# The first batch's convolutions on 32x32 tiles, and a new order of the later batches' jobs among the expert chunks

### What does this kernel compute?

```python
n = _ln_c(x)                              # over the channels of a pixel
value = dwconv(n, w_v, b_v, 1)            # depthwise 3x3, every pixel
query = dwconv(n, w_q, b_q, 1)
key   = dwconv(n, w_k, b_k, 2)            # every second pixel: 28x28 samples
off   = dwconv(n, w_off1, b_off1, 2)
offset = einsum('bhwc,pc->bhwp', gelu(layernorm(off)), w_off2)
pos = tanh(offset + ref)
v_sampled = grid_sample_bilinear(value, pos)
attn = einsum('bcm,bcn->bmn', query, key) * SCALE   # 12 heads a batch
out = einsum('bmn,bcn->bcm', attn, v_sampled)
x = x + einsum('bchw,oc->bohw', out, w_out)
t = to_tokens(x)
t = t + moe(_ln_t(t))     # top 2 of 4 experts, 96 -> 384 -> 96, exact gelu
```

### What does the change do?

In the first batch the queries (all three blocks) and the keys are convolved on TensorE by 32x32 diagonal tiles, like the values. The offsets' convolution stays on VectorE. Keys come out as plain channels by samples and are transposed from there; queries are put back into the quarter layout by 32-partition copies, shared by ScalarE and VectorE. The offsets' transposes stand before tap 7 of the values' second half, ScalarE empties them before that half, and a one-element Gelu stands ahead of the values. Fillers for TensorE (`keep_busy`) are added. Every entry of the four lists is new.

```diff
+OFF_BEFORE, OFFSETS_BEFORE, LONG_WAIT = 7, 4, 18
-KEYS_AHEAD = 8
-FIRST_KEYS = 4
 CHUNKS_AHEAD = [
...
-    dict(valT=(198, 198, 199, 199, 200, 200, 201), keyT=(204, 204), kv=(222, 226, 233, 233), mix=(233, 233, 234, 234),
-         y=(234, 234, 234, 234, 234, 234, 234, 234), x1T=(234, 234, 234, 234, 234, 234, 235),
-         x1c=(241, 241, 243, 243, 249, 249, 250), gateT=(249,)),
+    dict(valT=(190, 191, 192, 193, 193, 195, 195), keyT=(196, 198), kv=(220, 220, 220, 220), mix=(220, 220, 221, 221),
+         y=(221, 221, 222, 222, 223, 223, 223, 223), x1T=(222, 223, 223, 223, 223, 223, 223), x1c=(228, 230, 231, 232,
+         240, 252, 252), gateT=(236,)),
 ]
...
 SUMS_AHEAD = [(0, 0, 0, 0, 0, 0, 0, 0),
-              (15, 16, 17, 17, 18, 18, 19, 20),
-              (40, 41, 42, 42, 43, 43, 44, 44),
-              (67, 68, 69, 70, 70, 71, 71, 72)]
+              (14, 15, 16, 18, 20, 21, 21, 21),
+              (38, 39, 40, 41, 43, 43, 43, 43),
+              (66, 66, 66, 66, 66, 67, 67, 67)]
...
+            def tap_tiles(m, h, k, banks, before=lambda r: None):
+
+                dy, dx = k // 3 + h * (QH // 2), k % 3
+                for r in range(QUARTERS):
+                    before(r)
+                    rows = slice(r * CB, (r + 1) * CB)
+                    for i in range(BLOCKS):
+                        last = nc.tensor.matmul(banks[r][i * CB:(i + 1) * CB, 0:YPIX].rearrange("c (h w) -> c h w", w=W), small_diag[rows, m, i, k, :],
+                                                xpad[rows, i, dy:dy + QH // 2, dx:dx + W], start=(k == 0), stop=(k == TAPS - 1))
+                    if k == TAPS - 1:
+                        last.then_inc(query_full if m else plain_full, 1)
+
+            def plain_values(b):
...
+                for k in range(TAPS):
+                    tap_tiles(0, 0, k, plain_banks[0])
+                tap_tiles(0, 1, 0, plain_banks[1], emptied)
+                for k in range(1, TAPS):
+                    if k == OFF_BEFORE:
+                        to_samples(b, "offT", off, off_conv, 1)
+                    tap_tiles(0, 1, k, plain_banks[1])
+
+            def plain_keys(taps):
...
+                            last = nc.tensor.matmul(key_banks[r][i * CB:(i + 1) * CB, 0:QSAMP].rearrange("c (h w) -> c h w", w=WK), key_diag[rows, i, k, :],
+                                                    xpad[rows, i, k // 3:k // 3 + QH:2, k % 3:k % 3 + W:2], start=(k == 0), stop=(k == TAPS - 1))
...
             def first_rest(b, plan, chunks_to):
-                values_to_tokens(b)
-                keep_busy(5)
+                keep_busy(8)
+                values_to_tokens(b, lambda s: keep_busy(1 if s > 1 else 0))
                 off_to_channels(b)
-                keep_busy(2)
+                pe.wait_ge(key_ready, BLOCKS)
+                plain_keys(range(OFFSETS_BEFORE))
                 offsets(b)
+                plain_keys(range(OFFSETS_BEFORE, TAPS))
+                pe.wait_ge(small_ready, 2 * BLOCKS)
+                queries(0)
+                plain_key_to_samples(b)
                 x_to_tokens(b + 1, slots=range(EARLY_SLOTS))
-                pe.wait_ge(diag_ready, 2)
-                convolve(2)
-                to_samples(b, "keyT", key, key_conv, b + 1)
-                convolve(2)
+                queries(1)
                 x_to_tokens(b + 1, slots=range(EARLY_SLOTS, QT))
+                pe.wait_ge(query_by_act, 2)
+                keep_busy(LONG_WAIT)
                 key_values(b, range(QUARTERS))
                 mixes(b)
...
             def head(b):
                 x_to_tokens(b)
                 act.wait_ge(pad_zero, 1)
                 scaled(b)
                 padded(b)
+                act.wait_ge(ye_ready, FREE_OUTPUTS)
+                nc.scalar.activation(head_start[:, 0:1], head_start[:, 0:1], ACT.Gelu)
                 act.wait_ge(conv_in, 64)
-                plain_values()
+                plain_values(0)
                 off_to_samples(b)
+                plain_values(1)
...
+            def queries(h):
+
+                for r in (0, 1) if h == 0 else (0, 2, 3):
+                    dve.wait_ge(query_full, h * QUARTERS + r + 1)
+                    for i in range(BLOCKS):
+                        rows = slice(i * CB, (i + 1) * CB)
+                        last = v.tensor_scalar(query[r * CB:(r + 1) * CB, i, h * YPIX:(h + 1) * YPIX], query_banks[h][r][rows, 0:YPIX],
+                                               bias_of[rows, 1:2], None, ALU.add)
...
             def first_rest(b, turn):
-                for k in range(FIRST_KEYS, KEYS_AHEAD):
-                    key_tap(k)
                 raw_positions(b, no_turn)
                 positions(b, no_turn)
-                for k in range(KEYS_AHEAD, TAPS):
-                    key_tap(k)
-                for k in range(TAPS):
-                    query_tap(b, k)
-                sample(b, no_turn)
+                queries(0)
+                sample(b, no_turn, lambda q: queries(1) if q == 2 else None)
                 mask_kv(b, no_turn)
```

More of the change, by code:

```diff
@@ L71, in act_jobs @@
     order = jobs(0, "xT", NG) + jobs(0, "pad", 2 * BLOCKS) + jobs(0, "offT", 2) + jobs(0, "valT", QT) + jobs(0, "offc", 2)
-    order += jobs(1, "xT", NG)[:EARLY_SLOTS] + jobs(0, "keyT", 2) + jobs(1, "xT", NG)[EARLY_SLOTS:] + jobs(0, "mix", QUARTERS) + jobs(0, "x1T", NG) + jobs(1, "pad", 2 * BLOCKS)
+    order += jobs(0, "keyT", 2) + jobs(1, "xT", NG) + jobs(0, "mix", QUARTERS) + jobs(0, "x1T", NG) + jobs(1, "pad", 2 * BLOCKS)
     order += jobs(0, "gateT", 1) + jobs(1, "offT", 2) + jobs(1, "offc", 2)
@@ new lines @@
+    dict(valT=(115, 116, 116, 117, 118, 119, 119), xT=(120, 123, 123, 123, 123, 124, 124), keyT=(131, 134), pad=(143,
+         144, 144, 145, 145, 145), kv=(145, 145, 145, 145), mix=(145, 145, 145, 145), y=(145, 145, 145, 145, 145, 145,
+         145, 145), x1T=(145, 145, 145, 145, 145, 145, 146), offT=(147, 148), x1c=(150, 151, 154, 155, 158, 158, 159),
+         gateT=(158,), offc=(166, 166), offs=(168,)),
+    dict(valT=(190, 191, 192, 193, 193, 195, 195), keyT=(196, 198), kv=(220, 220, 220, 220), mix=(220, 220, 221, 221),
+         y=(221, 221, 222, 222, 223, 223, 223, 223), x1T=(222, 223, 223, 223, 223, 223, 223), x1c=(228, 230, 231, 232,
+         240, 252, 252), gateT=(236,)),
@@ L144 @@
-    dict(valT=(198, 198, 199, 199, 200, 200, 201), keyT=(204, 204), mix=(233, 233, 234, 234),
-         x1T=(234, 234, 234, 234, 234, 234, 235), x1n=(239, 241, 243), x1c=(241, 242, 245, 245, 249, 249, 250),
-         exp=(243,), gateT=(249,)),
+    dict(x1n=(0, 0, 0), x1c=(0, 0, 0, 2, 3, 4, 5), exp=(0,), gateT=(2,), offT=(11, 11), offc=(18, 18), tanh=(21,)),
+    dict(valT=(42, 43, 45, 45, 45, 46, 47), xT=(47, 50, 50, 50, 50, 51, 54), keyT=(55, 64), xn=(66, 68, 68), pad=(68,
+         68, 69, 69, 72, 72), mix=(72, 72, 72, 72), x1T=(72, 72, 72, 72, 72, 72, 73), offT=(74, 75), x1n=(76, 77, 80),
+         x1c=(77, 77, 81, 81, 83, 84, 85), exp=(79,), gateT=(83,), offc=(92, 92), tanh=(96,)),
@@ new lines @@
+    dict(valT=(115, 116, 117, 117, 118, 119, 119), xT=(120, 123, 123, 123, 123, 126, 126), keyT=(134, 134), xn=(141,
+         142, 143), pad=(144, 144, 144, 144, 145, 145), mix=(145, 145, 145, 145), x1T=(145, 145, 145, 145, 145, 146,
+         146), offT=(148, 148), x1n=(150, 152, 156), x1c=(151, 152, 157, 157, 158, 158, 159), exp=(154,),
+         gateT=(158,), offc=(167, 167), tanh=(169,)),
+    dict(valT=(191, 192, 192, 193, 194, 195, 195), keyT=(196, 198), mix=(220, 220, 221, 221), x1T=(223, 223, 223, 223,
+         223, 223, 223), x1n=(227, 230, 233), x1c=(228, 230, 233, 236, 245, 252, 252), exp=(231,), gateT=(240,)),
@@ L211, in build @@
         fold = sb("fold", [128, CB])
-        bias_of = sb("bias_of", [C, 2])
+        bias_of = sb("bias_of", [C, 3])
         ln_gb = sb("ln_gb", [C, 2])
@@ L331, in build @@
         plain_done = sem("plain_done")
-        conv_full = sem("conv_full")
-        conv_done = sem("conv_done")
+        key_ready = sem("key_ready")
+        key_full = sem("key_full")
+        key_done = sem("key_done")
+        query_full = sem("query_full")
+        query_by_act = sem("query_by_act")
+        query_by_dve = sem("query_by_dve")
         weights_split = sem("weights_split")
@@ L406, in dved @@
             return dve_job(b, name, g)[1]
-        first_convs = [(QUERY, i, h) for i in range(2) for h in range(2)]
         plain_banks = [(ph[0], ph[1], py[0], py[1]), (pd[0], pd[1], ph[0], ph[1])]
-        def dve_blocks(b):
-            return [2] if first(b) else range(BLOCKS)
+        key_banks = (ph[0], ph[1], pd[1], py[1])
+        query_banks = [(ph[0], ph[1], pd[1], py[1]), (py[0], pd[0], ph[0], ph[1])]
         flat = table.rearrange("r c -> (r c)")
@@ new lines, in plain_values, with emptied @@
+            def plain_values(b):
+                def emptied(r):
+                    if r >= 2:
+                        pe.wait_ge(plain_done, r - 1)
+                for k in range(TAPS):
```

(106 more changed lines are left out.)

37 lines of the change are left out of this document (10 added, 27 removed), and 24 rows, old and new, of the table OUTPUTS_AHEAD.

### Where does the old version spend its time?

The page is one execution under the profiler, slowest core; times in us unless marked ns, Lnnn a source line. Parts: engine busy times, 40 slices in busy tenths (PEclk is TensorE's granted clock), DMA queues, the critical chain, the costliest instruction groups (busy, mean ns, idle before and its releaser), DMA issues.

```text
span 723.1 us, 10664 instructions
## 1 busy us (share of the span) xinstructions
PE 693.2 (96%) x3709; PEld 491.0 (68%) x3709; DVE 571.7 (79%) x1503; ACT 386.4 (53%) x726; POOL 210.3 (29%) x185
## 2 busy tenths in 40 slices
PE   9889998999999999999999999999998998999995
PEld 9676667666776666666767665666655665888884
DVE  6988378899999677899997686999963375677774
ACT  2441218444555428534646247545433166999995
POOL 3006300011158300111186101121384122344443
PEclk9999999999999999999999999999999999999999
DMA  8053100245555511454655314355545111111111
GB/s 203 14 147 90 33 1 1 69 77 106 122 159 108 100 19 20 102 134 98 177 107 114 68 15 82 60 109 105 164 109 108 29 49 42 49 56 63 54 50 36
DMA packets 29956, 58.79 MB, mean 81 GB/s; under 512 B 6384, under 2 KB 20432, under 8 KB 29616
## 3 DMA queue, kind: packets, MB, share of 16 engines
q0 software_dynamic: 11584, 17.90, 16.1%
q1 hardware_dynamic: 14336, 32.64, 15.2%
q10 hardware_dynamic: 3984, 7.57, 3.4%
HBM read 30.37 MB, written 14.65 MB: 62 GB/s over the span
## 4 chain that ended last, share of the span: by engine, by line
PE 81%; ACT 6%; DVE 4%; DMA 3%; POOL 3%; issue 2%; POOLq 0%; ACTq 0%
PE py L785 22%; PE pd L698 8%; PE ph L801 6%; PE ph L803 5%; PE ph L802 5%; PE ph L593 3%; PE pa L544 3%; PE pa L686 3%; PE ph L821 2%; PE ph L823 2%; PE ph L822 2%; PE py L833 2%; PE py L836 2%; PE py L834 2%; POOL big L1522 2%
## 5 line engine op out<-in xcount | busy, mean ns | idle before, releaser
L785 PE MATMUL py<-hid,w 128*96 128x448 f32 x504 | 234.1, 545 | 12.8 <-ACT hid L1056 8.6
L1056 ACT ACTIVATE hid<-ph,b 128x448 f32<-128x448 f32 x252 | 158.9, 632 | 144.9 <-PE ph L803 141.5
L801 PE MATMUL ph<-x_hi,w_hi 96*128 96x448 f32 x252 | 164.3, 652 | 0.0
L1533 POOL DMA_DIRECT2D xbuf<-ye x76 | 63.8, 840 | 323.4 <-DMA xbuf<-ye 159.2
L1522 POOL DMA_INDIRECT big<-value_table,rows x64 | 86.1, 1346 | 75.1 <-DVE rows L1246 42.5
L785 PEld LDWEIGHTS py<-hid,w 128*96 128x96 f32 x504 | 81.2, 164 | 31.6 <-ACT hid L1056 14.2
L803 PE MATMUL ph<-x_hi,w_lo 96*128 96x448 f32 x252 | 92.8, 368 | 0.0
L802 PE MATMUL ph<-x_lo,w_hi 96*128 96x448 f32 x252 | 92.0, 365 | 0.0
L1469 DVE SCALAR_TENSOR_TENSOR ye<-py,b,gate_all 96x448 f32<-96x448 f32 x112 | 75.3, 674 | 11.5 <-PE py L785 8.1
L1535 POOL TENSOR_TENSOR xbuf<-xbuf,ye 96x448 f32<-96x448 f32 x36 | 54.1, 1503 | 99.2 <-DVE ye L1469 96.5
L1496 DVE TENSOR_TENSOR hid_lo<-hid,hid_hi 128x448 fp32r<-128x448 f32 x84 | 59.4, 708 | 27.9 <-ACT hid L1065 27.5
(11 more groups left out here) (177 smaller groups left out, 1075.7 us busy)
## 6 DMA issues: line engine op xcount, KB each, us to landing
gate_all<-gate_rows SPq DMA_DIRECT2D x56, 336.0 KB, 3.5
xbuf<-ye POOLq DMA_DIRECT2D x76, 168.0 KB, 3.5
value_table<-valT ACTq DMA_DIRECT2D x6, 1176.0 KB, 8.1
out<-xbuf SPq DMA_DIRECT2D x28, 168.0 KB, 2.0
xbuf<-in_x SPq DMA_DIRECT2D x3, 1176.0 KB, 10.9
value_table<-valT SPq DMA_DIRECT2D x2, 672.0 KB, 5.8
big<-value_table,rows POOLq DMA_INDIRECT x64, 2.9
value_table<-valT SPq DMA_DIRECT2D x2, 504.0 KB, 6.3
```

The costliest lines, as they stand in the source:

```text
L785: nc.tensor.matmul(py[e % 2][0:C, 0:GPIX], w2[:, c, :], hid[:, k % 3, :], start=(j == 0), stop=(j == CPE - 1)).then_inc(hid_used, 1)
L801: nc.tensor.matmul(bank, w1_hi[:, cols], xh(b, g), start=True, stop=False)
L1056: nc.scalar.activation(hid[:, k % 3, :], ph[k % 2][:, 0:GPIX], ACT.Gelu, bias=b1[:, k % NCH:k % NCH + 1]).then_inc(hid_act, 1)
L1533: pool.dma_start(to, ye[0:C, e, :], accum_op=ALU.add).then_inc(ye_summed, 16)
```

### What were the times without the change?

| | |
|---|---|
| median of 3 runs | 732.95 us (725.91 to 739.62) |
| the profiled execution's own time | 724.9 us |
| its span | 723.1 us |
| PE busy | 693.2 us, 96% |
| DVE busy | 571.7 us, 79% |
| ACT busy | 386.4 us, 53% |
| POOL busy | 210.3 us, 29% |
| chain that ended last | PE 81%, ACT 6%, DVE 4%, DMA 3%, POOL 3% |

### Faster or slower?

Run time went up by 4.7%.

The changed kernel takes 763.37 us (median of 10 runs, 757.05 to 766.04), against 728.4 us for the kernel before (10 runs, 725.68 to 739.62). The ratio is 1.0469, with a 95% interval of 1.0429 to 1.0509: slower by about 35 us, where 726 us had been forecast. The profiled execution has a span of 766.3 us, 43.2 us over the 723.1 us of before; the two profiled executions stand further apart than the medians, so the traces show where the time goes, and the medians how much.

The account below looks back on a forecast made before the run. The prediction took GpSimd's gathers alone to bind the first batch, and TensorE, nearly always busy, to leave little to win behind it. 733 us less 4.5 (earlier gathers) less 2 (better order) gave about 726 us, range 715 to 735.

Parts of the forecast that it names:

- TensorE's work is the same, only in another order: Behind the first batch: TensorE busy 143.53 of 150 us (450 to 600), so better placement wins at most 6.5 us; 2 counted.
- The other side's 738 us: Last batch's key-value products before chunk 220 instead of 233: TensorE stands some 11 us, about 738 us; slower given 0.06.
- Gathers 4 to 5 us earlier: First batch: offsets' transposes before the values' last taps and early Gelu table bring gathers, and all behind them, forward 4 to 5 us.
- Gathers alone bind: End of the first batch: TensorE's convolutions end some 6 us ahead of GpSimd's gathers, so the gathers alone set the end.
- The convolutions' sizes: First batch on TensorE: queries some 13 us for three blocks where two cost 24.8 us, keys about 6 us.

### Why was the prediction wrong?

**The main cause, which the prediction did not have.** The change makes the kernel about 35 us slower because of the new order of the later batches, and most of that comes from two lines of the list of sums. With the new lists alone on the old convolutions the kernel took 761.42 us, against 730.5 for the kernel before; with the new convolutions alone it took 734.05. In the changed kernel, putting back only the old sums of batches 1 and 2 took the time from 763.37 to 745.09 us; putting only these new sums into the kernel with new convolutions and old lists took it from 1.0076 to 1.0365 of the kernel before. The mechanism is in the trace: GpSimd adds an output by a DMA and may issue the next only when the last has landed. The new list puts two such sums together among the gathers, so GpSimd stands (7.83 and 3.12 us in batch 1), and the gathers behind it stand too. Batch 1's gathers took 44.75 us, before 31.72, and TensorE waited 10.7 us at its key-value products. In the traces the kernel with the old sums put back won 13.2 us in batch 1, 11.6 in batch 2 and nothing behind them. The new list also has seven sums instead of five among batch 1's gathers; by their own length of 0.98 us each the two more are a small part of it, but a list with as many and none paired was not tried.

**"TensorE's work is the same, only in another order" and 2 us won.** This is the step that failed. It bounded the new order by what could be won, the 6.5 us that TensorE stood idle in 150 us, and looked for a loss in one place only, the last batch, at a chance of 0.06 for a slower kernel. The new lists alone cost 30.9 us. A kernel that has TensorE busy nearly all of the time in its middle has little to win from an order and much to lose: every wait that a list makes on another engine is new time. From 140 to 640 us TensorE was busy 487.70 us in the kernel before and 462.93 in the changed one, and the clock granted in this stretch went from 1.00 to 0.96, so the time is lost twice. The prediction read the places of TensorE's jobs and not the list of sums against GpSimd's gathers. The old list steps by at most one between two pairs of gathers; the new one steps by two at three places in batches 1 and 2. That could be read from the diff.

**The other side's 738 us.** As the strongest way to a slower kernel the prediction named the last batch's key-value products, before chunk 220 instead of 233, where TensorE might stand for some 11 us. That is the right kind of mechanism, samples that are not there when TensorE comes to the products, but in the wrong batch and through the wrong list. The old places are 222, 226, 233 and 233, so only two of the four products move by 13 chunks and the first by 2. Putting back the last batch's entries, with the sums already spaced, gave 746.5 us, no gain over 745.09. The waits came in batches 1 and 2, through slower gathers. About 10 us of the lists' cost lie in other entries; the traces put them behind the first products of batch 2, and which entries they are stays open.

**Gathers 4 to 5 us earlier.** The prediction had the offsets' transposes and the Gelu table come sooner, and with them the gathers. The first half held: the offsets' norm started at 37.89 us, 4 us earlier. But 1.7 us of that come from values that began sooner, which the prediction did not count. The second half failed: the gathers started at 62.54 us, 4 us later. On TensorE four key taps now stand ahead of the offset products, TensorE stopped for 3.60 us in the midst of them, and behind the stop the granted clock was 0.50, its lower level. The prediction named only the value transposes as holding part of it back. With the offset products ahead of all key taps and the old lists the gathers did start at 56.81 us, 1.8 us earlier than in the kernel before, held by the landing of the value table, a bound that the prediction did not name. That kernel took 739.48 us: the earlier start did not move the end.

**"Gathers alone bind".** They did not. The sum let TensorE end 6 us ahead of them. It left out the next batch's transposes behind the queries, 3.98 us from 81.67 us on in the kernel before. In the changed kernel 7.00 us of fillers stand between these transposes and the key-value products, from 85.65 us on, and held the products until 92.58 though the samples ended at 89.95. The samples themselves ended 5.3 us later than before, because VectorE copied queries between them until 86.36 us. With the old lists, and VectorE freed of the second half's query copies, the samples ended at 87.10 us and VectorE waited 6.87 us for the fillers to end. Without the fillers as well the first mask came at 87.10 us, but then ScalarE's query copies and a clock of 0.59 took all but 1.2 us of it back, and the two kernels measured 733.49 and 736.13 us, 1.005 and 1.0051 of the kernel before. The price left out is that of the transposes, of the query copies on 32 partitions and of the fillers.

**The convolutions' sizes** were about right: the queries took some 15 us on TensorE for a predicted 13, and the keys' first four taps 2.0 us where the stop did not fall among them, so some 4.5 for all nine (an estimate) for a predicted 6. But the new convolutions alone cost some 3.5 us where the prediction had them win 4.5.

### What carries over to other kernels?

Read a new order for every engine that shares a queue, not for the busiest alone: where one engine issues both transfers that others need soon and transfers that must wait for their predecessor, put at most one of the second kind between two of the first. When an engine is busy 96% of the time, bound a reordering by what each moved job can make it wait for, and not by its idle time; here the gain was bounded at 6.5 us in the stretch looked at, and the loss was 31. And work taken off an engine ahead of a stage's end is worth nothing until the next thing that ends the stage, here fillers, copies and the clock, moves too.

### What did the runs show of the hardware that was not expected?

A sum of 168 KB lands after 3.4 us in the median, but the one issued at 232.98 us, right behind gathers, took 8.22 us. The Trainium skill, page "DMA: Bandwidth & Descriptors", section "Anatomy of one DMA", fits a transfer that GpSimd issues as 2.0 us plus its bytes at 436 KB a us; an estimate from it is 2.4 us for a sum. The traces of this case do not agree with it, neither at 3.4 us nor among gathers, and the measurement decides. That the gathers in the same queue delay the sum is argued from their order and was not tried alone.

TensorE stopped for 3.60 us from 50.6 to 54.2 us in the changed kernel, in the midst of key taps, while it waited for nothing that the profile shows; in the runs with the new convolutions such a stop took 1.32 to 3.60 us, and the kernel before has none. The DMA engines were full in it (share 1.04, 323 GB/s, the value table going out and the input coming in), but from 50 to 54 us they were as full in the kernel before (1.12, 317 GB/s) without a stop. What differs is one 16 KB packet of the instruction queue, which lies in the stretch (where the stop was 1.32 and 2.74 us, shortly ahead of it); the kernel before has none from 49 to 56 us. The Trainium skill, page "Runtime: NRT & Kernel Launch", section "Instruction fetch mechanics", says that engines refill their instructions in 16 KiB blocks by DMA and that this is mostly hidden. The packet agrees with that; that TensorE waited for it is inferred, and if so it was not hidden here, with the DMA engines full.

Behind that stop the granted clock was 0.50 for 12 us, and it was 0.79 from 240 to 280 us, a stretch that holds the wait of 10.7 us, against 1.00 in the same stretch of the kernel before: a wait cost TensorE its own length and then slower products. The fillers show the other price: 18 pairs took 7.00 us in front of the key-value products, and leaving them out brought a clock of 0.59 from 90 to 98 us and no gain in time.
